# A two-layer Perceiver on one core: the ends of the first cross attention taken into its program, a gate sigmoid as one ScalarE function, and the expert gate taken into the expert program

### What does this kernel compute?

```python
x = x + L0_xattn(_layernorm(x), ctx)    # ctx: 2 x 2048 x 512
x = x + L0_attn(_layernorm(x))
x = x + L0_ffn(_layernorm(x))
x = x + L1_xattn(_layernorm(x), ctx, ctx)
x = x + L1_attn(_layernorm(x))
x = x + L1_ffn(_layernorm(x))

# L0_xattn: 16 heads of 64
lat, ctx = layer_norm(latents, g, b), layer_norm(context, g2, b2)
q = lat @ Wq;  k, v = split(ctx @ Wkv);  k = apply_rope(k, cos, sin)
attn = softmax(clip(q @ k.T / 8, -11, 11))
out = attn @ v @ Wo + bo

# L0_ffn: 8 experts, the best 2 by gate, all computed densely
t = x * rsqrt(mean(x * x) + EPS) * norm_scale
logits = t @ gate_w + gate_b            # top 2, softmax over them -> w
h = t @ w1 + b1
x_glu = minimum(h[..., ::2], 7.0);  x_lin = clip(h[..., 1::2], -7.0, 7.0)
act = x_glu * sigmoid(1.702 * x_glu) * (x_lin + 1.0)
y = sum_e w[:, e] * (act @ w2 + b2)
```

### What was edited?

In the first cross attention the programs for constants and latents and the projection go away, and their work stands in the attention's own program. The weight tiles are laid out anew (first key tile, first value tile, second of each, two query tiles). The first context chunk and the keys come first; the latents are turned after the first keys, and each query tile is multiplied unsplit, in one float32 pass, within units 0 and 1. The output weight is split into the key weight's buffers during the last unit, and the projection runs batch by batch, the first batch's before the last unit's outputs. The next layer's first tiles are split there too. In the experts, Silu with scale 1.702 gives the scaled product of input and sigmoid, 1/1.702 goes into the product with the linear half, and the added 1 goes into that half's bias and bounds, so a VectorE product falls away. The gate's steps stand ahead of the first expert tile, its turned gates after the second up tile and its bias product after the fourth, in PSUM banks of their own.

```diff
-X0_WQ, X0_WK, X0_WV, X0_WO = 0, 2, 4, 6
+X0_K, X0_V, X0_Q, X0_WO = (0, 2), (1, 3), (4, 5), 6
...
-def constants(c, n0_col, n0_cols):
-    with nc.Block(no_gpsimd_drain=True) as block:
...
+                sp.dma_start(c.x[:], c.dram["x"].rearrange("b p d -> p b d")).then_inc(c.x_loaded, 16)
                 load(0)
                 sp.dma_start(col[:, 0, :], c.dram["ln_ctx_g"]).then_inc(tables, 16)
                 sp.dma_start(col[:, 1, :], c.dram["ln_ctx_b"]).then_inc(tables, 16)
+                c.load_weight(sp, X0_K[0])
+                c.load_weight(sp, X0_V[0])
+                sp.dma_start(lat[:, 0, :], c.dram["ln_lat_g"]).then_inc(lat_ready, 16)
+                sp.dma_start(lat[:, 1, :], c.dram["ln_lat_b"]).then_inc(lat_ready, 16)
                 sp.dma_start(cos[:], c.dram["cos"]).then_inc(tables, 16)
                 sp.dma_start(sin[:], c.dram["sin"]).then_inc(tables, 16)
+                c.load_weight(sp, X0_K[1])
                 load(1)
-                for t in range(X0_WV, X0_WO):
+                c.load_weight(sp, X0_V[1])
+                for t in X0_Q:
                     c.load_weight(sp, t)
                 sp.dma_start(bias[:], c.dram["x0_bo"].partition_broadcast(P)).then_inc(bias_ready, 16)
                 for n in range(2, 4):
                     load(n)
-                for t in range(X0_WK + RAW, X0_WO + RAW):
+                for t in range(X0_WO, X0_WO + RAW):
                     c.load_weight(sp, t)
                 for n in range(4, CHUNKS):
                     load(n)
+                for t in range(X0_WO + RAW, X0_WO + RAW + 2):
+                    c.load_weight(sp, t)
...
-                c.split_hi(act, X0_WK, to=wk_hi[:, 0])
...
+                act.wait_ge(c.const_ready, 1)
+                lat_root_of(0)
                 root_of(0)
-                root_of(1)
+                c.split_hi(act, X0_K[0], to=wk_hi[:, 0])
+                lat_root_of(1)
                 for half in range(2):
                     context_out(0, half)
-                c.split_hi(act, X0_WK + 1, to=wk_hi[:, 1])
-                for t in range(2):
-                    c.split_hi(act, X0_WV + t)
+                c.split_hi(act, X0_V[0], to=c.w_hi[:, 0])
+                act.wait_ge(lat_ready, 32)
+                for k in range(KC):
+                    act.wait_ge(xt_turned, 1)
+                    act.activation(xt[:, k, :], c.psum[:, BS + 2 + k // 2, T * (k % 2):T * (k % 2) + T], ACT.Identity,
+                                   scale=lat[:, 0, k:k + 1], bias=lat[:, 1, k:k + 1]).then_inc(xt_ready, 1)
+                root_of(1)
+                c.split_hi(act, X0_K[1], to=wk_hi[:, 1])
+                c.split_hi(act, X0_V[1], to=c.w_hi[:, 1])
...
                     for j in range(NT):
+                        if m == UNITS - 1:
+                            act.wait_ge(k_ready, TG * UNITS)
+                            c.split_hi(act, X0_WO + j, to=wk_hi[:, j])
                         values(m, j)
+                    if m < 2:
+                        queries(m)
                 for g in range(G):
                     high(0, g)
                 exps(UNITS - 1)
-                act.sem_inc(c.w_used, 2)
                 for t in range(2):
-                    c.split_hi(act, X0_WO + t)
+                    c.split_hi(act, A0_WQK + t, to=c.w_hi[:, c.slot(A0_WQK + t)])
+                act.sem_inc(c.w_used, 6)
                 for g in range(G):
                     high(1, g)
                 act.wait_ge(hi_ready, B * G)
...
+                dve.memset(c.eps[:], EPS).then_inc(c.const_ready, 1)
+                dve.wait_ge(c.x_loaded, 16)
+                lat_spread(0, c.x)
                 spread(0)
-                for p in range(1, 8, 2):
-                    dve.wait_ge(q_ready, p + 1)
-                    dve.tensor_copy(q[:, p // 2, 1, :], c.psum[:, p % 4, 0:T]).then_inc(q_swapped_out, 1)
-                spread(1)
+                lat_norm(0, c.x, c.a)
                 norm(0)
-                c.split_lo(dve, X0_WK, to=wk_lo[:, 0], hi=wk_hi[:, 0])
+                lat_spread(1, c.a)
+                c.split_lo(dve, X0_K[0], to=wk_lo[:, 0], hi=wk_hi[:, 0])
+                lat_norm(1, c.a, lat_a)
                 for half in range(2):
                     context_lo(0, half)
+                c.split_lo(dve, X0_V[0], to=c.w_lo[:, 0], hi=c.w_hi[:, 0])
+                spread(1)
                 norm(1)
-                c.split_lo(dve, X0_WK + 1, to=wk_lo[:, 1], hi=wk_hi[:, 1])
-                for t in range(2):
-                    c.split_lo(dve, X0_WV + t)
-                dve.wait_ge(consts, 2)
...
                     rotate(m, 0)
                     rotate(m, 1)
+                    if m == 0:
+                        c.split_lo(dve, X0_K[1], to=wk_lo[:, 1], hi=wk_hi[:, 1])
+                        c.split_lo(dve, X0_V[1], to=c.w_lo[:, 1], hi=c.w_hi[:, 1])
...
+                    if m < 2:
+                        queries(m)
...
+                for t in range(2):
+                    c.split_lo(dve, X0_WO + t, to=wk_lo[:, t], hi=wk_hi[:, t])
                 for g in range(G):
                     low(0, g)
+                dve.wait_ge(bias_ready, 16)
                 clamp(UNITS - 1)
                 add(UNITS - 1)
-                dve.wait_ge(bias_ready, 16)
                 for b in range(B):
                     dve.tensor_tensor(c.x[:, b, :], c.x[:, b, :], bias[:], ALU.add).then_inc(x_biased, 1)
-                for t in range(2):
-                    c.split_lo(dve, X0_WO + t)
                 for g in range(G):
                     divide(1, g)
+                c.split_lo(dve, A0_WQK, to=c.w_lo[:, c.slot(A0_WQK)], hi=c.w_hi[:, c.slot(A0_WQK)])
+                dve.wait_ge(x_biased, B)
                 for g in range(G):
                     low(1, g)
+                for b in range(B):
+                    dve.wait_ge(y_ready, b + 1)
+                    dve.tensor_tensor(c.x[:, b, :], c.x[:, b, :], c.psum[:, out_bank(b), :], ALU.add).then_inc(x_biased, 1)
                 dve.wait_ge(lo_ready, B * G)
-                dve.wait_ge(x_biased, B)
...
+                def queries(half):
+
+                    t = X0_Q[half]
+                    pe.wait_ge(c.raw_ready[t % RAW], 16 * (t // RAW) + 16)
+                    pe.wait_ge(xt_ready, KC)
+                    if half == 1:
+                        pe.wait_ge(p_ready, HG)
+                    for i in range(4):
+                        w = slice(i * P, (i + 1) * P)
+                        for k in range(KC):
+                            mm = pe.matmul(c.psum[:, BS + i, 0:T], c.raw[:, t % RAW, k, w], xt[:, k, :], start=k == 0, stop=k == KC - 1)
+                        mm.then_inc(q_ready, 1)
+
+                def turn_latents():
+                    pe.wait_ge(lat_normed, 2 * B)
                     for k in range(KC):
-                        w = slice((p % 4) * P, (p % 4 + 1) * P)
-                        mm = three_passes(pe, c.psum[:, p % 4, 0:T], (c.w_hi[:, t % 2, k, w], c.w_lo[:, t % 2, k, w]),
-                                          (c.xt_hi[:, k, :], c.xt_lo[:, k, :]), k == 0, k == KC - 1)
-                    mm.then_inc(q_ready, 1)
+                        for b in range(B):
+                            at = T * (k % 2) + P * b
+                            x = pe.transpose(c.psum[:, BS + 2 + k // 2, at:at + P], lat_a[:, b, k * P:(k + 1) * P], c.ident[:])
+                    x.then_inc(xt_turned, 1)
...
+                    if m < 2:
+                        pe.wait_ge(q_out, 2 * m + 2)
+                        pe.wait_ge(q_swapped_out, 2 * m + 2)
...
+                def sums(b, g):
+
+                    pe.wait_ge(added, 2 * (PER * (b + 1) - G + g + 1))
+                    if (b, g) == (B - 1, 0):
+                        pe.wait_ge(v_out, NT * UNITS)
+                    elif b == B - 1:
...
+                    mm.then_inc(d_ready, 1)
+
+                def project(b):
+
+                    tokens = slice(b * P, (b + 1) * P)
+                    if b == 0:
+                        pe.wait_ge(c.lo_ready, X0_WO + 2)
+                        pe.wait_ge(v_out, NT * UNITS)
+                    for t in range(2):
+                        pe.wait_ge(lo_ready, G * b + t + 1)
+                        for k in range(KC):
+                            mm = three_passes(pe, c.psum[:, out_bank(b), :], (ot_hi[:, KC * t + k, tokens], ot_lo[:, KC * t + k, tokens]),
+                                              (wk_hi[:, t, k, :], wk_lo[:, t, k, :]), t == k == 0, t == 1 and k == KC - 1)
+                    mm.then_inc(y_ready, 1)
+
+                pe.wait_ge(consts, 3)
                 for half in range(2):
                     turn(0, half, BS + half)
-                pe.wait_ge(consts, 2)
                 for m in range(UNITS):
                     n = m // 2
                     for t in range(TG):
                         project_k(m, t)
+                    if m == 0:
+                        turn_latents()
```

(203 more changed lines are left out.)

123 lines of the change are left out of this document (13 added, 110 removed).

### Where does the old version spend its time?

How to read it: one execution, slowest core, us unless ns; L and a number is a source line. 1 busy time by engine, 2 the same in 40 slices (tenths; PEclk the granted TensorE clock), 3 DMA queues, 4 the chain that set the end, 5 groups by cost and what they waited for, 6 DMA issues and landing times. The chain is left out here.

```text
span 2016.8 us, 37272 instructions
## 1 busy us (share of the span) xinstructions
PE 1825.7 (91%) x15780; PEld 1608.9 (80%) x15780; DVE 1307.1 (65%) x1637; ACT 906.8 (45%) x1340; POOL 182.2 (9%) x100
## 2 busy tenths in 40 slices
PE   4999999999956895999997998999699989799997
PEld 4888888888845774999996887887599987677786
DVE  5666667666556755887874435544659555588885
ACT  3433343443235432655553226324523444388774
POOL 0233222222301000000000000000020000000011
PEclk8999999999977996999997999999899999699999
DMA  5200000000013341555453110100055313378874
GB/s 214 95 22 23 12 22 12 23 12 12 2 47 125 123 149 67 187 183 193 172 201 123 42 32 3 43 22 2 22 175 178 134 64 105 125 280 298 300 282 166
DMA packets 38658, 216.28 MB, mean 107 GB/s; under 512 B 5344, under 2 KB 5600, under 8 KB 14832
## 3 DMA queue, kind: packets, MB, share of 16 engines
q1 hardware_dynamic: 37360, 205.76, 29.1%
q0 software_dynamic: 1152, 8.39, 1.1%
HBM read 213.61 MB, written 0.52 MB: 106 GB/s over the span
## 5 line engine op out<-in xcount | busy, mean ns | idle before, releaser
L149 DVE TENSOR_TENSOR w_lo<-raw,w_hi 128x2048 fp32r<-128x2048 f32 x116 | 264.6, 2291 | 94.0 <-ACT w_hi L141 90.5
L141 ACT CAST w_hi<-raw 128x2048 fp32r<-128x2048 f32 x114 | 216.2, 1909 | 215.4 <-PE psum L164 122.8
L162 PE MATMUL psum<-xt_hi,w_hi 128*128 128x256 f32 x848 | 247.8, 292 | 21.6 <-DVE w_lo L149 9.3
L163 PE MATMUL psum<-xt_lo,w_hi 128*128 128x256 f32 x848 | 244.8, 289 | 0.0
L164 PE MATMUL psum<-xt_hi,w_lo 128*128 128x256 f32 x848 | 244.5, 288 | 0.0
L162 PEld LDWEIGHTS psum<-xt_hi,w_hi 128*128 128x128 f32 x848 | 167.9, 198 | 25.5 <-issue 11.9
L163 PEld LDWEIGHTS psum<-xt_lo,w_hi 128*128 128x128 f32 x848 | 167.9, 198 | 0.3
L164 PEld LDWEIGHTS psum<-xt_hi,w_lo 128*128 128x128 f32 x848 | 167.6, 198 | 0.0
L1655 DVE TENSOR_REDUCE at_mx<-psum 128x2 f32<-128x512 f32 x128 | 79.6, 686 | 135.4 <-PE psum L1755 135.4
L162 PE MATMUL psum<-x_ct_hi,x_wk_hi 128*128 128x256 f32 x512 | 148.4, 290 | 4.2 <-DVE x_ct_lo L629 4.2
L163 PE MATMUL psum<-x_ct_lo,x_wk_hi 128*128 128x256 f32 x512 | 144.8, 283 | 0.0
(11 more groups left out here) (345 smaller groups left out, 4564.4 us busy)
## 6 DMA issues: line engine op xcount, KB each, us to landing
raw<-in_weights SPq DMA_DIRECT2D x174, 1024.0 KB, 4.9
x_raw<-in_ctx SPq DMA_DIRECT2D x32, 512.0 KB, 3.6
a_bv<-in_a_bv SPq DMA_DIRECT2D x1, 2048.0 KB, 7.2
x_cos<-in_cos SPq DMA_DIRECT2D x1, 1024.0 KB, 5.5
x_sin<-in_sin SPq DMA_DIRECT2D x1, 1024.0 KB, 7.6
residual<-in_x SPq DMA_DIRECT2D x1, 512.0 KB, 3.6
x_bias<-in_x_bo SPq DMA_DIRECT2D x2, 256.0 KB, 7.4
a_bias<-in_a_bo SPq DMA_DIRECT2D x2, 256.0 KB, 6.5
```

The source lines that it names most:

```text
L141: act.copy(to, self.raw[:, first % RAW]).then_inc(self.hi_ready, 1)
L149: dve.tensor_tensor(to, self.raw[:, first % RAW], hi.bitcast(F32), ALU.subtract)\
L162: pe.matmul(out, lhs[0], rhs[0], start=first, stop=False)
L163: pe.matmul(out, lhs[0], rhs[1], start=False, stop=False)
```

### What were the times without the change?

| | us |
|---|---|
| median of 3 runs | 2021.77 (2020.98 to 2023.73) |
| the profiled execution | 2018.46, span 2016.8 |
| granted TensorE clock, mean of the span | 0.956 |
| TensorE busy / VectorE busy / ScalarE busy | 1825.7 / 1307.1 / 906.8 |
| TensorE on the eight query products | 21.4 to 35.0 |
| first cross attention, from its start to the next layer's normalization | 0 to 595.9 |
| experts' gate and dense experts | 781.7 to about 1070 |
| one table load of ScalarE (the first, for the square root) | 1.28 |

### Faster or slower?

Change in run time: -1.1%.

The changed kernel took 1999.4 us (median; 1996.4 to 2000.5), against 2022.0 us in the same comparison: ratio 0.989, interval 0.988 to 0.990, 22.6 us less. The profiled execution took 1999.36 us, span 1997.7 us, mean granted clock 0.958 (the clock that TensorE was given, as a share of full speed).

The account below looks back on a forecast made before the run. TensorE was taken to bound the expert loop, so gains had to come from three edges where it stands still: 5 + 9 + 10 = 24 us, from 2021.8 to about 1998 us, 8 times in 10 between 1987 and 2009.

Parts of the forecast that it names:

- Silu and one VectorE product less buy nothing in the expert tiles: Expert loop: TensorE busy all 240 us, VectorE 194 us, so a lighter VectorE chain and another sigmoid gain nothing.
- the strongest way to slower: Expert up tiles: if Silu shared no table, 32 loads of 1.28 us, 41 us in all, giving about 2039 us.
- Gate: Gate of the experts: up products start right behind the logits; 10.8 us less about 1 us of waits, 10 us gained.
- End of the attention: End of first cross attention: 7.1 us of projection hidden, 4.5 us of splits moved, 2.3 us added; about 9 us gained.
- Start: Kernel start: keys 19 us earlier, at about 25 us, but the queries' 13.6 us join TensorE's path; about 5 us stay.
- the sum, 24 us: Whole kernel: start 5, end of the attention 9 and gate 10 us together, taking 2021.8 to about 1998 us.

### Why was the prediction right, and where a term was off?

The kernel got 22.6 us faster, 2022.0 to 1999.4 us, mainly because TensorE stands idle for less time at two program edges: the end of the first cross attention and the gate of the experts. With the gate alone put back as a program of its own the kernel took 2008.6 us, with the attention's end alone put back 2008.7 us. Those two carry 18.5 of the 22.6 us. In the profiled executions TensorE is busy as long as before (1825.7 us, then 1827.2), while the span goes from 2016.8 to 1997.7 us: what went is idle time.

- *Silu and one VectorE product less buy nothing in the expert tiles.* Right: with Sigmoid and the product back the kernel took 1998.7 us against 1999.4, though VectorE then has 22.1 us more to do. The table load at each of the 32 tiles, which the prediction named as the strongest way to slower, did not come: ScalarE's timeline of the kernel after has one load ahead of the first Silu and none ahead of the next.

```profile
786.34 1.28 ACT L1350 ACT_TABLE_LOAD   x1
787.64 0.63 ACT L1350 ACTIVATE f_sig<-f_glu 128x512 f32<-128x512 f32 x1
...
793.21 0.63 ACT L1350 ACTIVATE f_sig<-f_glu 128x512 f32<-128x512 f32 x1 [0.61 <-DVE f_glu L1378]
```

  The Trainium skill says on "ScalarE activation tables: per-element evaluation and per-set limits", in "What a function is on this engine", that two functions of one set need no switch, and that the same instruction costs the same whichever table is read. This trace agrees: casts and biased copies go between the Silus without a load, and Silu and Sigmoid both take 629 ns.

- *Gate: about 10 us, as the up products follow the logits and the gate's products go between later tiles.* Right: the stage of gate and experts went from 314.4 to 304.2 us. The up products start right at the logits instead of 11.3 us behind them. The turned gates (0.4 us) and the bias product (2.0 us) now take TensorE's time between tiles, at a granted clock of 1.00; before, with TensorE mostly waiting, they took 0.6 and 3.8 us at 0.50.

- *End of the attention: about 9 us, from half the projection hidden and 4.5 us of splits moved, less one split of 2.3 us.* Right in kind and close in size: 10.4 us from the last unit's rotation to the next normalization in the profiled executions, 9.3 us by the run with the old end. From the last half splits to the last addition 7.8 us fell away where 7.1 were counted, and about 1 us went with the program's edge, which was not counted (2.3 us from the last addition to the next statistics before, 1.4 us after).

- *Start: the keys come 19 us sooner, the queries' 13.6 us move onto TensorE's path, and 5 us stay.* This term missed a step, and its parts were off both ways. The keys came 22.8 us sooner, as the rotary tables had landed at 16.4 us where 21 us were counted; the queries took 14.1 us (two times 7.07). From that alone the start should have given more than 5 us. From its beginning to the last unit the profiled execution gave 1.9 us, and the three others with the same start 0.2 to 1.3 us. The step that was missing is a wait: behind the first keys TensorE stood still for 4.8 us (0.8 us at that place before), since the root of the second chunk's variance stood in ScalarE's order behind the latents, which TensorE turns after those keys. The clock added to it. From 34.6 to 41.9 us the granted clock was 0.54, nearly all of it at the lower of TensorE's two levels (1.2 of 2.4 GHz), after the pause in which TensorE did nothing (busy time by stretch of the kernel after: length, then each engine, clock, DMA share, GB/s):

```profile
29.90:34.60 4.70, 0.00 (x0) 0.00 (x0) 2.40 (x6) 4.66 (x7) 0.00 (x0) 1.00 0.30 113
34.60:41.90 7.30, 6.65 (x18) 5.19 (x19) 6.16 (x5) 3.08 (x5) 6.06 (x2) 0.54 0.01 2
41.90:44.30 2.40, 2.40 (x11) 1.91 (x11) 0.00 (x0) 0.09 (x1) 1.24 (x1) 0.97 0.00 0
```

  The 24 value products from 35.9 to 44.3 us took 8.4 us. With ScalarE's root and two splits moved ahead of the latents, the granted clock stayed at 1.00 there, the same 24 products took 5.5 us, and the kernel 1991.2 us. The wait of 4.8 us cost 8 us: the value products start 5.2 us sooner without it (30.75 us instead of 35.90) and take 2.9 us less. The Trainium skill, "TensorE: Matmul & The Clock Gate", in "Part 1: The HAM clock gate", says that the throttled state is the default and that activity releases it; here the products went from 0.43 to 0.23 us apart within the run of values, as that has it.

That the sum, 24 us, came so near the measured 22.6 is partly luck, and the luck is in the start: keys that came 4 us earlier than counted met a wait that cost 8 us and was not counted. Without that wait the stage up to the last unit gave 9.5 us (546.7 to 537.2), nearly twice the 5 forecast, and the kernel was 30.4 us faster than before in its own comparison (2021.5 to 1991.2).

How much the start gave in the end is not settled. It was not put back alone. The runs with the gate and with the attention's end put back leave 4.1 of the 22.6 us to it and to all else, with intervals of 2 to 3 us to either side of each time, and the profiles show 1.9 us. But the profiles show 19.1 us in all: that of before, 2018.5 us, is the only one of its kernel and lies below every other execution that was timed (2019.3 to 2023.7).

What stays open besides: the code behind the gate and experts is the same, yet it took 934.2 us in the profile before and 935.6 to 936.0 us in all five after. The difference lies in the last layer's experts (281.7 us from their bias load to the store of the output before, 283.8 to 284.3 after); no run shows its cause.

### What carries over to other kernels?

When a stage is moved ahead, follow each engine's order, and not the data alone: here a 0.3 us step, behind an eviction which itself waited for TensorE, cost the kernel 8 us. That was the 4.8 us in which TensorE stood idle and the slower products behind them. Work that needs no result of the previous program can cover the edge to the next, as the gate and half the projection do here. A lighter chain on an engine that does not bound the stage was worth nothing here; putting it back alone is how that was seen.

### What did the runs show that was not expected?

The self attention, which was not touched, took 174.3 us in the changed kernel's profile and 171.5 us in the profiles of the four experiments, which have the same code there: the same work, at a granted clock of 0.83 and 0.94 in the third and fifth 30 us of that stage, where the run with Sigmoid put back has 0.89 and 1.00. A difference of 2 to 3 us in one profile says little about a stage. What the end of the attention and the gate were worth rests on the runs that put each back alone.
